# Who reads the three PSUM banks of a convolution unit: ScalarE for one, VectorE for two

### Which function is being tuned?

```python
# x: (32, 192, 56, 56) f32, weight: (192, 192*3*3), bias: (192,)
def _gn(v, G=32, eps=1e-5):
    g = v.reshape(B_, G, C_ // G, H_, W_)
    m = jnp.mean(g, axis=(2, 3, 4), keepdims=True)
    s = jnp.var(g, axis=(2, 3, 4), keepdims=True)
    return ((g - m) / jnp.sqrt(s + eps)).reshape(v.shape)

x = x + conv3x3(_gn(x), weight, padding=1) + bias[:, None, None]   # f32
```

### What was edited?

ScalarE copies only bank 0. VectorE reads bank 1 from PSUM as it forms sums and differences, multiplying by `unscale` or its negative, a per-partition scalar in SBUF, in the same instruction. It reads bank 2 from PSUM in `finish`, in two instructions, one for the first and one for the last row of the tiles. TensorE waits for `halves` before it writes bank 1 again, and for `finished` before bank 2.

```diff
-        prod = sb("prod", [P, 2, BANKS, 2 * MAXT * W])
+        prod = sb("prod", [P, 2, 2 * MAXT * W])
...
-                            pe.wait_ge(copied[b], 3 * k + t + 1)
+                            pe.wait_ge((copied, halves, finished)[b], 3 * k + t + 1)
...
-            def copy_bank(b, k, j, t):
+            def copy_first_bank(k, j, t):
 
                 n, g_par, c = 2 * TILES[j] * W, (j + t) % 2, t // 2
-                act.wait_ge(products, BANKS * (3 * k + t) + b + 1)
-                act.wait_ge((halves, finished)[b // 2], 3 * k + t + 1)
-                nc.scalar.mul(prod[:, g_par, b, 0:n], ps[:, BANKS * g_par + b, 0:n], unscale[:, c:c + 1])\
-                  .then_inc(copied[b], 1)
+                act.wait_ge(products, BANKS * (3 * k + t) + 1)
+                act.wait_ge(halves, 3 * k + t + 1)
+                nc.scalar.mul(prod[:, g_par, 0:n], ps[:, BANKS * g_par, 0:n], unscale[:, c:c + 1])\
+                  .then_inc(copied, 1)
...
             def form_halves(k, t, g_par, j):
 
-                n = 2 * TILES[j] * W
-                for b in (0, 1):
-                    dve.wait_ge(copied[b], 3 * k + t + 1 + FREE)
-                m13, m24 = prod[:, g_par, 0, 0:n], prod[:, g_par, 1, 0:n]
-                nc.vector.tensor_tensor(sums[:, g_par, 0:n], m13, m24, ALU.add)
-                nc.vector.tensor_tensor(difs[:, g_par, 0:n], m13, m24, ALU.subtract).then_inc(halves, 1)
+                n, c = 2 * TILES[j] * W, t // 2
+                dve.wait_ge(copied, 3 * k + t + 1 + FREE)
+                dve.wait_ge(products, BANKS * (3 * k + t) + 2)
+                m13, m24 = prod[:, g_par, 0:n], ps[:, BANKS * g_par + 1, 0:n]
+                nc.vector.scalar_tensor_tensor(sums[:, g_par, 0:n], m24, unscale[:, c:c + 1], m13, ALU.mult, ALU.add)
+                nc.vector.scalar_tensor_tensor(difs[:, g_par, 0:n], m24, neg_unscale[:, c:c + 1], m13,
+                                               ALU.mult, ALU.add).then_inc(halves, 1)
...
                 dve.wait_ge(residual, 3 * k + t + 1)
-                dve.wait_ge(copied[2], 3 * k + t + 1 + FREE)
-                y = xt[:, par, t, FIRST_ROW[j]:FIRST_ROW[j] + OUT * n]\
-                    .rearrange("p (t i) c -> p t i c", i=OUT)[:, :, 0:OUT:OUT - 1]
-                m05 = prod[:, g_par, 2, 0:2 * n * W].rearrange("p (i t c) -> p t i c", i=2, c=W)
-                nc.vector.tensor_tensor(y, m05, y, ALU.add).then_inc(finished, 1)
+                dve.wait_ge(products, BANKS * (3 * k + t) + 3)
+                y = xt[:, par, t, FIRST_ROW[j]:FIRST_ROW[j] + OUT * n].rearrange("p (t i) c -> p t i c", i=OUT)
+                for i, row in enumerate((0, OUT - 1)):
+                    m = ps[:, BANKS * g_par + 2, i * n * W:(i + 1) * n * W].rearrange("p (t c) -> p t c", c=W)
+                    ins = nc.vector.scalar_tensor_tensor(y[:, :, row], m, unscale[:, t // 2:t // 2 + 1], y[:, :, row],
+                                                         ALU.mult, ALU.add)
+                ins.then_inc(finished, 1)
```

More of the change, by code:

```diff
@@ L132, in preact_conv @@
         unscale = sb("unscale", [P, 2])
+        neg_unscale = sb("neg_unscale", [P, 2])
         scales = sb("scales", [P, 4, 2])
@@ L213, in preact_conv @@
         products = sem("products")
-        copied = [sem(f"copied{b}") for b in range(BANKS)]
+        copied = sem("copied")
         halves = sem("halves")
@@ L487, in _ @@
                 high(q, t, k)
-            def copy_bank(b, k, j, t):
+            def copy_first_bank(k, j, t):
                 n, g_par, c = 2 * TILES[j] * W, (j + t) % 2, t // 2
-                act.wait_ge(products, BANKS * (3 * k + t) + b + 1)
-                act.wait_ge((halves, finished)[b // 2], 3 * k + t + 1)
-                nc.scalar.mul(prod[:, g_par, b, 0:n], ps[:, BANKS * g_par + b, 0:n], unscale[:, c:c + 1])\
-                  .then_inc(copied[b], 1)
+                act.wait_ge(products, BANKS * (3 * k + t) + 1)
+                act.wait_ge(halves, 3 * k + t + 1)
+                nc.scalar.mul(prod[:, g_par, 0:n], ps[:, BANKS * g_par, 0:n], unscale[:, c:c + 1])\
+                  .then_inc(copied, 1)
             act.wait_ge(weights_ready, 1)
-            for b in (0, 1):
-                copy_bank(b, 0, 0, A)
+            copy_first_bank(0, 0, A)
             def body(m, last=False):
@@ L507, in body @@
                         for t in (A, B, R):
-                            late = (j, t) == (1, R)
-                            if not late:
-                                copy_bank(2, k, j, t)
                             if (j, t) == (2, B) and not final:
@@ L521, in body @@
                                 high(LEAD + 3 * k + t, t, (j + ahead) % STEPS)
[L522 to L529, removed]
+                            if t != R:
+                                copy_first_bank(k, j, t + 1)
+                            elif not (final and j == STEPS - 1):
+                                copy_first_bank(k + 1, (j + 1) % STEPS, A)
                             nt, nj = (t + 1) % 3, j + {A: 1, B: 2, R: 2}[t]
@@ L730, in _ @@
             nc.vector.memset(group_mask[0:REST, 3:4], 0.0).then_inc(cleared, 1)
-            for free in copied + [halves, finished]:
+            for free in (copied, halves, finished):
                 dve.sem_inc(free, FREE)
@@ L741, in _ @@
             link(nc.vector.tensor_scalar(unscale[:], scales[:, 2], 1.0 / (U_SCALE * V_SCALE), None, ALU.mult))
+            link(nc.vector.tensor_scalar(neg_unscale[:], unscale[:], -1.0, None, ALU.mult))
             link(nc.vector.reciprocal(scales[:, 3], unscale[:]))
```

### What does the profiler show before the change?

One profiled execution on the slowest core, in us unless ns is written; L12 is line 12 of the kernel. 1 busy time (PEld: TensorE's weight loads), 2 busy tenths in 40 slices (PEclk: granted clock), 3 DMA queues, 4 the chain that ended last, 5 costly groups with the idle time before them and its releaser, 6 DMA issues.

```text
span 1618.8 us, 53827 instructions
## 1 busy us (share of the span) xinstructions
PE 1478.5 (91%) x21764; PEld 1417.5 (88%) x21764; DVE 1543.7 (95%) x3356; ACT 1000.9 (62%) x1292; POOL 138.1 (9%) x327
## 2 busy tenths in 40 slices
PE   0598998989989899998989989899998989989998
PEld 0498998989979898898989989899898979989998
DVE  5898999999899999999999999999998999999999
ACT  6484674847648475585856748466574856748444
POOL 1102010100201002010010101001020010101000
PEclk9999999999999999999999999999999999999999
DMA  7363735548265383744737365383643747356343
GB/s 215 91 194 99 201 121 142 173 113 241 66 188 147 95 240 90 189 142 109 217 106 213 101 180 157 90 243 95 194 132 93 222 112 207 113 150 179 97 123 94
DMA packets 78283, 241.82 MB, mean 149 GB/s; under 512 B 13744, under 2 KB 28208, under 8 KB 71856
## 3 DMA queue, kind: packets, MB, share of 16 engines
q1 hardware_dynamic: 78000, 237.87, 51.7%
HBM read 80.94 MB, written 77.07 MB: 98 GB/s over the span
## 4 chain that ended last, share of the span: by engine, by line
issue 72%; PE 11%; POOL 7%; DVE 4%; DMA 3%; SPq 1%; ACT 1%; POOLq 0%; ACTq 0%; DVEq 0%
PE ps L359 11%; DMA xt<-w_cols 2%; DMA xt<-x 1%; POOL r L596 1%; POOL r L594 1%; POOL picked L572 1%; POOL dev L585 1%; POOL split_spread L567 0%; DVE diff L645 0%; POOL neg_group L573 0%; POOL split_spread L568 0%; POOL split_mean L568 0%; ACT prod L494 0%; DVE part L696 0%; DVE xt L707 0%
## 5 line engine op out<-in xcount | busy, mean ns | idle before, releaser
L359 PE MATMUL ps<-va,ua 128*128 128x224 f16 (+1 forms) x13824 | 1113.4, 251 | 96.4 <-DMA st<-vr 71.9
L359 PEld LDWEIGHTS ps<-va,ua 128*128 128x128 f16 x13824 | 909.0, 103 | 140.9 <-issue 112.9
L359 PE MATMUL ps<-st,ur 128*128 128x224 f16 (+3 forms) x4608 | 496.3, 250 | 0.0
L444 ACT CAST va<-v 128x1344 f16<-128x1344 f32 (+1 forms) x128 | 150.2, 1173 | 381.2 <-DVE v L665 381.2
L494 ACT ACTIVATE prod<-ps,unscale 128x448 f32<-128x448 f32 (+1 forms) x576 | 315.1, 580 | 45.2 <-PE ps L359 44.8
L359 PEld LDWEIGHTS ps<-st,ur 128*128 128x128 f16 (+1 forms) x4608 | 316.9, 103 | 6.4
L359 PE MATMUL ps<-st,us 128*128 128x224 f16 (+3 forms) x1536 | 290.1, 250 | 0.0
L359 PE MATMUL ps<-st,ul 128*128 128x224 f16 (+3 forms) x1536 | 289.9, 249 | 0.0
L707 DVE SCALAR_TENSOR_TENSOR xt<-part,biases,xt 128x448 f32<-128x448 f32 (+1 forms) x384 | 222.2, 620 | 0.0
L435 ACT ACTIVATE norm<-xt,shift,rstd 128x1008 f32<-128x1008 f32 (+1 forms) x192 | 213.3, 1111 | 0.0
L645 DVE TENSOR_TENSOR diff<-norm 128x896 f32<-128x896 f32 x192 | 185.9, 968 | 14.2 <-ACT norm L435 14.1
(11 more groups left out here) (85 smaller groups left out, 865.7 us busy)
## 6 DMA issues: line engine op xcount, KB each, us to landing
xt<-x SPq DMA_DIRECT2D x32, 1568.0 KB, 11.8
st<-vr SPq DMA_DIRECT2D x288, 174.0 KB, 3.5
out<-xt SPq DMA_DIRECT2D x96, 448.0 KB, 2.7
out<-xt SPq DMA_DIRECT2D x128, 224.0 KB, 3.0
xt<-x SPq DMA_DIRECT2D x32, 784.0 KB, 16.9
st<-vr SPq DMA_DIRECT2D x96, 173.9 KB, 3.8
st<-vr SPq DMA_DIRECT2D x96, 87.0 KB, 2.4
out<-xt SPq DMA_DIRECT2D x32, 112.0 KB, 2.2
```

Source lines behind the costliest of these rows:

```text
L359: mm = nc.tensor.matmul(ps[at, BANKS * g_par + b, at_cols], lhs, tile_of(i, which, kx), start=(i_term == 0), stop=(i_term == len(terms) - 1))
L444: nc.scalar.copy(to[:, :, :, 1:1 + W].rearrange("p t s c -> p (t s) c"), v[:, 0:n].rearrange("p t s c -> p (t s) c")).then_inc(high_ready, 1)
```

### How long did it take before?

| | |
|---|---|
| time, median of three runs | 1619.25 us (1608.66 to 1620.33) |
| span of the profiled execution | 1618.8 us |
| VectorE (DVE) busy | 1543.7 us, 95% |
| TensorE (PE) busy | 1478.5 us, 91% |
| ScalarE (ACT) busy | 1000.9 us, 62% |
| GpSimd (POOL) busy | 138.1 us, 9% |
| mean granted TensorE clock | 0.975 |

### What was expected?

The prediction took VectorE to bound the kernel in the steady stretch: 1619 us, plus 60 for VectorE's added work, less 15 for shorter waits on ScalarE, gave 1664 us, range 1642 to 1688.

### Did it help?

Run time went up by 4.5%.

The changed kernel takes 1689.52 us (median of four runs, 1687.20 to 1694.08) against 1616.08 us for the kernel before, now the median of four runs: a ratio of 1.0451, 95% interval 1.0396 to 1.0506. It is slower, as forecast, but by 73 us and not by 45, and just outside the range.

What follows compares the result with a forecast made beforehand.

Steps and rivals of the forecast that it cites:

- slower, by more than 1%: Whole kernel: the predicted outcome, given a chance of 0.83, against 0.12 for within 1% and 0.05 for faster by over 1%.
- more work for an engine without room: VectorE in the steady stretch, busy 389.5 of 400 us, was to take on scaling from ScalarE, the engine with slack.
- what the new instructions cost: VectorE per unit: 0.12 us for sum and difference, 0.19 us for finish; about 60 us over 192 units.
- reading PSUM is nearly free for VectorE: VectorE's PSUM source: a 128-element copy out of PSUM took 291 ns, against 0.29 us worked out for SBUF.
- bank 2 of a unit needs only the finish of two units earlier, so that should not stop it: TensorE's wait for bank 2: banks come back later, but this was claimed not to stop TensorE; no time was added.
- nearly all on the path: VectorE's added work, 0.30 to 0.32 us a unit, about 60 us in 192 units, was to lengthen the time almost fully.
- 15 us back from a quicker ScalarE: VectorE's waits for ScalarE, 14.1 us for normalised rows and the same size for casts and copies: about half removed.

### Why was the prediction right in direction and wrong in its reason and size?

**The main cause.** The kernel became slower because TensorE may write bank 2 of a unit again only when VectorE has finished with it, at the end of the unit, and no longer after ScalarE's copy near its start. With the later release of banks 1 and 2 alone put into the kernel before, every instruction left as it was, it took 1703.70 us against 1643.40 us on the same chip, ratio 1.0384 (1.0353 to 1.0416); the whole change has 1.0451 in one group of runs and 1.0342 in another. That it is bank 2's release and not bank 1's is seen in two runs: with both banks released late, TensorE waited 60.2 us for the finishing instruction and never for the sums and differences; with bank 2's part of the change alone, and bank 1 released early, the ratio is 1.0360. VectorE's added work is a second limit, close behind: with a third bank to repair the release, the changed kernel was still 2.3% slower than the kernel before (1.0232), and only with the work lightened as well was the loss gone (0.9982). TensorE, which used to run well ahead, waited 56.6 us in all for the finishing instruction and then came late with the matmuls of the group variances, for which VectorE waited 46.9 us in place of 11.3. The two wait for each other in a chain of 101.2 us per pair of images: 26.6 us of VectorE, 6.8 us to the start of the next pair, 67.7 us of TensorE without a gap. Over the whole execution TensorE is idle for 50.4 us more than before; the other 16.2 us of the 66.6 us by which the profiled span grew are busy time of TensorE with the same matmuls, at a lower mean granted clock, 0.960 against 0.975.

| kernel | us | ratio to before, same chip |
|---|---|---|
| changed, first group of runs | 1689.52 | 1.0451 |
| changed, third group of runs | 1689.99 | 1.0342 |
| changed, constants for scalars from a tile (44 us less work on VectorE, the true factor of banks 1 and 2 left out) | 1685.65 | 1.0264 |
| changed, three banks in turn for bank 2 | 1682.15 | 1.0232 |
| changed, three banks and constants | 1631.25 | 0.9982 |
| before, with the late release of banks 1 and 2 alone | 1703.70 | 1.0384 |
| before, with bank 2's part of the change alone | 1699.86 | 1.0360 |

**Right: slower, by more than 1%.** The reason given, more work for an engine without room, would have been enough for the direction: with bank 2's release repaired it leaves 2.3% (1682.15 against 1643.40 us). But it was not the limit that came first, so the direction was right in part by luck.

**Right: what the new instructions cost.** The prediction took 0.06 us for a scalar read from a tile, twice in the sum and difference and twice in the finish, and 0.07 us for one more instruction, 60 us in all. VectorE's busy time grew by 53.6 us. With constants in place of the scalars it fell by 44.2 us, 58 ns in each of the 768 instructions, where 0.06 us in each would be 46 us.

**Right: reading PSUM is nearly free for VectorE here.** The sum from PSUM took 674 ns and an instruction of the same size on SBUF tiles, also with a scalar from a tile, 676; with constants it was 631 against 628 in one run. The Trainium skill, "VectorE: DVE Perf Modes", section on the TRN2 errata, gives 120 cycles plus the elements for PSUM to SBUF and 58 for SBUF to SBUF. At its clock of 0.96 GHz that would be an estimated 65 ns more per instruction; these traces do not show it for an instruction that reads one tensor from PSUM and one from SBUF, and the measurement decides.

**Wrong, the step that failed: "bank 2 of a unit needs only the finish of two units earlier, so that should not stop it".** The prediction counted units, put this wait at nothing, and did not ask how far ahead TensorE must be. Measured, TensorE waited 31 times and 56.6 us for that finish. The units are not alike: a pair ends in three short units, VectorE prepares short ones while TensorE multiplies long ones, and the variance matmuls stand in TensorE's order one unit after the place where VectorE wants their result. There the lead is spent. With the finish as the release VectorE had to wait at all 16 variance copies, where it had waited at 7.

**Wrong: "nearly all on the path".** VectorE's added work is on the chain only in 26.6 of 101.2 us. Taking 44 us of it away left the time at 1685.65 us, 4 us less (another chip; by the ratios 0.8 to 1.9 points), and the rest went into waits: the one for the variances rose to 69.9 us and the one for normalised rows to 19.5. VectorE's 389.5 busy of 400 us were read as proof that it is the limit, but an engine that is busy 95% of the time, as in the changed kernel, can still be paced by another.

**Partly wrong: 15 us back from a quicker ScalarE.** The prediction expected half of ScalarE's waits, some 28 us, to go. The wait for normalised rows did fall from 14.1 to 2.2 us. It did not reach the time, since VectorE then waited for TensorE.

**How the two limits stand to each other.** With the release repaired the kernel took 1682.15 us, and VectorE was busy at 95%; with the work lightened it took 1685.65 us; with both 1631.25 us, where the kernel before took 1633.99. So the work alone, once the release is repaired, is worth 2.3% of the kernel before, and the late release alone 3.8%; together they are worth 3.4% or 4.5%, about the larger and not the sum. A forecast from one of them alone gets the direction and part of the size without naming the limit that comes first, which is what happened here.

**Still open.** In every kernel TensorE has a hole of 3.6 to 6.4 us where one pair ends and the next begins. The trace names a DMA of the stacked rows for most of them in the kernel before, and nothing in most pairs of the changed one. There are 14 such holes in 15 pair boundaries, one at each return of TensorE's loop over the pairs. At the last boundary, where its program goes on behind the loop, the changed kernel has none (busy us of PE, weight load, DVE, ACT and POOL, then granted clock, DMA share, GB/s):

```profile
1590.00:1594.00 4.00, 4.00 (x29) 3.34 (x28) 3.90 (x11) 2.62 (x3) 0.00 (x0) 0.63 0.00 0
```

So the hole may go with the loop's return. But with three banks and constants TensorE is idle for 3.2 us at that last boundary too, by the trace for a DMA, and no run tried it.

The GpSimd steps of the statistics also took different times in different kernels (`split_spread` 562 ns before, 2405 ns after), which was not pursued. They do not carry the loss: with the late release alone that step took 563 ns. With three banks in turn TensorE waited 44.2 us for them.

### What carries over to other kernels?

Whoever reads PSUM directly to save a copy also moves the moment at which the bank is free, from the copy to the end of the reader's work. Before such a change, find the place in the loop where TensorE's lead is smallest and ask whether it survives; a share of busy time does not tell it, a pair of mutual waits does. And when one repair gives next to nothing, try the second limit together with it before dropping it: here about 4 and 8 us, each alone, became 59.

The Trainium skill, "Trainium Kernel Development and Optimization", section Best Practices, says that consistent bubbles can mean that SBUF or PSUM ran out. These traces agree: TensorE's bubbles at bank 2 (56.6 us, 31 times) are gone when bank 2's products have three PSUM banks in turn.

### What was not expected of the hardware?

A scalar from a tile costs VectorE a fixed time: 58 ns per instruction in a run where 768 instructions lost it. It is the same at 448 elements (674 ns with such a scalar, 616 for a constant) and at 112 (326 and 267).

In the changed kernel's pair from 743 to 845 us TensorE's granted clock falls to half, the 1.2 GHz level, as TensorE takes up work again after its wait for the finish, and it stays there over the hole at the pair's start. The stretches, in the same columns:

```profile
766.90:770.10 3.20, 0.12 (x6) 0.04 (x4) 3.10 (x8) 2.58 (x4) 0.00 (x0) 1.00 0.94 230
770.10:771.00 0.90, 0.90 (x26) 0.90 (x28) 0.90 (x3) 0.00 (x0) 0.00 (x0) 0.66 0.94 210
771.00:772.60 1.60, 1.60 (x36) 1.43 (x32) 1.60 (x4) 0.00 (x0) 0.00 (x0) 0.50 0.98 217
772.60:776.90 4.30, 0.05 (x2) 0.00 (x0) 4.20 (x11) 2.68 (x3) 0.00 (x0) 0.50 0.11 29
776.90:780.00 3.10, 3.09 (x17) 2.48 (x18) 3.10 (x9) 0.09 (x1) 0.00 (x0) 0.50 0.22 79
780.00:784.00 4.00, 4.00 (x40) 3.75 (x39) 3.90 (x12) 2.18 (x3) 0.00 (x0) 0.92 0.00 0
784.00:788.00 4.00, 4.00 (x43) 3.87 (x41) 4.00 (x8) 0.78 (x1) 0.00 (x0) 1.00 0.26 61
```

TensorE stood idle for 3.08 us before 770.07 and for 4.26 us before 776.91. It is busy in all of the last three stretches, but starts 17 matmuls in the 3.1 us of the first and 43 in the 4 us of the last. So an idle stretch costs more than its length, inside the very stretch that paces the pair. In the kernel before the clock falls at a pair's start too, but there one idle stretch goes ahead of it, of 5.55 us:

```profile
742.00:748.20 6.20, 0.66 (x27) 0.51 (x21) 6.10 (x15) 3.54 (x6) 0.00 (x0) 0.89 0.79 188
748.20:752.00 3.80, 3.79 (x21) 3.01 (x22) 3.70 (x11) 2.09 (x4) 0.00 (x0) 0.50 0.62 147
752.00:756.00 4.00, 4.00 (x34) 3.60 (x33) 4.00 (x9) 1.36 (x2) 0.00 (x0) 0.79 0.16 57
```

So the clock is most likely a part of the loss: its mean over the execution is 0.960 against 0.975, and TensorE is busy for 16.2 us more with the same matmuls.

The kernel before, the same program, took 1616, 1643 and 1634 us in three groups of runs, the last two on different chips, while the changed one took 1689.5 in the first and 1690.0 in the third. Why is open.
